# One block for the second feed-forward and the attention over gathered keys

### Which function is being tuned?

```python
# second layer's feed-forward
h = shift_token(x); h = (h - mu) / jnp.sqrt(var + 1e-05) * lg + lb
a, g = jnp.split(h @ w1 + b1, 2, axis=-1)
x = x + (a * jax.nn.gelu(g, approximate=False)) @ w2 + b2
# attention over gathered keys
_, idx = jax.lax.top_k(I, kk)
key_c = (c_kv @ W_uk)[bi, idx]; value = (c_kv @ W_uv)[bi, idx]
query_c, query_r = c_q @ W_uq, _pope(c_q @ W_qr, angles_q)
key_r = _pope((x @ W_kr)[bi, idx], angles_k)
scores = (einsum('bhld,bhlkd->bhlk', q_c, k_c) + einsum('bhld,blkd->bhlk', q_r, key_r)) * scale
attn = jax.nn.softmax(scores, axis=-1)
out = einsum('bhlk,bhlkd->bhld', attn, v) @ W_out
```

### What was edited?

`bridge` is gone as a block. Its functions move into `attend` unchanged but for the buffers' names, and each engine's calls of both stand in one order. The buffers of both are views of one tile, `late`. Waits are added where a block's end stood before. The calls that follow the shared part are reordered too, and the spinning matmuls change place. In the core of the diff, calls of `bridge` and the functions that moved are left out:

```diff
+    late = sb("late", [P, 20, L])
+    V = late[:, 0:4, :].rearrange("p n t -> p (n t)").rearrange("p (a u d) -> p a u d", a=2, u=8)
+    PT = late[:, 4:12, :].rearrange("p n t -> p (n t)").rearrange("p (a q w s) -> p a q w s", a=2, q=4, w=NW_T)
+    SC = late[:, 12:20, :].rearrange("p n t -> p (n t)").rearrange("p (a q w s) -> p a q w s", a=2, q=4, w=NW_T)
+    hTb, sqb, lnb, hnb, x2b = (late[:, n, :] for n in range(5))
+    glb, hidb = late[:, 5:7, :], late[:, 7:10, :]
+    soft = late[:, 12:16, :].rearrange("p (c a) t -> p c a t", c=2)
+    prod, prodb = late[:, 16:18, :], late[:, 18:20, :]
...
             def gather(n):
+                if n < 2:
+                    pe.wait_ge(*a.soft_ready(b, 1))
...
             def local_scores(i):
                 rS.start(pe, b, f"s{i}", a.jprob_ready, i + 1)
+                if i == 0:
+                    pe.wait_ge(*a.soft_ready(b, 2))
+                    pe.wait_ge(*a.hid_ready(b, 3 * LAYERS))
+                    pe.wait_ge(*a.content_kept(b, 2))
+                    pe.wait_ge(*a.qb_ready(b, 2))
...
+            def fill(count):
+                pe.wait_ge(*a.kept_sine0(b, QTR * TILES // 2))
+                spin(nc, k, k.PS[:, 4, :], count)
...
+            rope_queries(0)
+            centre()
+            content_queries(0)
+            rope_queries(1)
+            variance()
             gather(0)
             gather(1)
-            local_scores(0)
+            content_queries(1)
+            up(0)
             gather(2)
             gather(3)
+            up(1)
+            up(2)
+            down()
+            turn_values(0, 0)
+            local_scores(0)
             far_scores(0)
             gather(4)
             gather(5)
-            turn_values(0, 0)
             turn_values(0, 1)
...
             gather(8)
+            gather(9)
             probs_T(0, 2)
             probs_T(0, 3)
-            gather(9)
+            gather(10)
+            gather(11)
             turn_values(1, 0)
             turn_values(1, 1)
-            gather(10)
-            gather(11)
+            local_scores(2)
             weigh(0)
+            far_scores(2)
+            project_out(0)
             gather(12)
-            project_out(0)
+            turn_back(0)
             gather(13)
-            turn_back(0)
-            local_scores(2)
             probs_T(1, 0)
...
-            far_scores(2)
+            gather(14)
             weigh(1)
-            gather(14)
+            gather(15)
             project_out(1)
-            gather(15)
+            local_scores(3)
             turn_back(1)
-            local_scores(3)
+            far_scores(3)
             probs_T(2, 0)
-            far_scores(3)
...
             turn_values(3, 0)
+            weigh(2)
             turn_values(3, 1)
-            weigh(2)
-            spin(nc, k, k.PS[:, 4, :], 8)
-            spin(nc, k, k.PS[:, 4, :], 9)
+            fill(8)
+            fill(9)
+            fill(3)
             project_out(2)
...
-            spin(nc, k, k.PS[:, 4, :], 3)
             weigh(3)
...
         def _(sp):
             load_idx(2)
             load_idx(3)
+            swap_queries()
             load_idx(4)
             load_idx(5)
             if b < B - 1:
+                sp.wait_ge(*a.x2_ready(b, LAYERS))
...
         def _(act):
+            exp_ln_table()
+            shift_x1()
+            magnitude(0)
+            exponential(0)
+            logarithm(0)
+            square_centred()
+            magnitude(1)
+            log_variance()
+            inverse_std()
             keep_content(0)
+            exponential(1)
             keep_content(1)
+            logarithm(1)
+            gelu(0)
+            keep_queries(0)
+            keep_queries(1)
             keep_content(2)
+            gelu(1)
+            gelu(2)
             keep_content(3)
+            gate()
+            exp_ln_table()
+            keep_values(0, 0)
             keep_content(4)
...
         def _(dve):
+            shift_x1()
             one_hots(0)
             one_hots(1)
+            softplus(0)
+            turn_rope(0)
+            sum_rope(0)
+            norm_hidden()
             keep_rope(0)
+            one_hots(2)
             keep_rope(1)
-            one_hots(2)
             one_hots(3)
+            softplus(1)
+            hidden(0)
+            turn_rope(1)
+            sum_rope(1)
+            hidden(1)
+            local_products(0)
+            local_sums(0)
+            hidden(2)
+            local_products(1)
+            local_sums(1)
             keep_rope(2)
             keep_rope(3)
+            add_hidden()
             one_hots(4)
             one_hots(5)
...
+            join_max(2)
             gate_out(0)
+            add_residual(0)
+            one_hots(14)
+            one_hots(15)
+            join_recips(2)
             keep_rope(12)
```

More of the change, by code:

```diff
@@ L243, in __init__ @@
         self.qb_ready = sem("qb_ready", 2)
+        self.gate_ready = sem("gate_ready", 1)
         self.content_kept = sem("content_kept", 2)
@@ L1152, in _, with attend @@
             add_heads(1)
-def bridge(nc, b, k, scope):
-    F = mybir.dt.float32
-    ALU, ACT = mybir.AluOpType, mybir.ActivationFunctionType
+def attend(nc, b, k, scope):
+    F, BF, FH = mybir.dt.float32, mybir.dt.bfloat16, mybir.dt.float16
+    ALU, ACT, AX = mybir.AluOpType, mybir.ActivationFunctionType, mybir.AxisListType
     a, C, W = k.sems, k.C, k.W
@@ L1162, in sb @@
         return k.sb(f"{name}_{b}", shape, dt, scope)
[L1163 to L1166, removed]
+    QTR = FAR // RB
+    NF = TILES * QTR
+    COLS = SLOTS + P
+    onehot = sb("onehot", [P, 2, TILES, RB * P], BF)
+    KC, KA, KS = (sb(n, [P, 2, 8, GR, FAR]) for n in ("KC", "KA", "KS"))
+    late = sb("late", [P, 20, L])
[6 more added lines that the diff above has]
+    prod, prodb = late[:, 16:18, :], late[:, 18:20, :]
+    nmax, bias, rsum, rrec = (sb(n, [P, 2, 4, NW_T]) for n in ("jmax", "jbias", "jsum", "jrec"))
+    OT, fT, o_sb = sb("OT", [P, 2, P]), sb("fT", [P, P])[:, :], sb("o_sb", [P, 2, D])
+    rS, rG, rX, rY, rZ, rW, rU = k.rS, k.rG, k.rX, k.rY, k.rZ, k.rW, k.rU
     last_layer = LAYERS - 1
+    S4 = k.PS[:, 0:4, :].rearrange("p q (w s) -> p q w s", w=NW_T)
     def tile(i):
@@ L1188, in per_head, with quarter, unit_bank, gathered @@
         return x.rearrange("p a (h t) -> p a h t", h=4)
+    def quarter(q):
+        return slice(32 * q, 32 * q + 32)
+    def unit_bank(n):
+        return ((k.Wb, rW), (k.Ub, rU))[n % 2]
+    def gathered(n):
+        return k.PS[:, 4 + n % 2, :]
+    def by_token(part):
+        return part.rearrange("p (r t g) -> p t g r", r=RB, g=GR)
+    def kept(K, n):
+        i, q = n // QTR, n % QTR
+        return K[:, i % 2, :, :, q * RB:(q + 1) * RB]
     with nc.Block() as block:
@@ L1218, in centre @@
                 rY.start(pe, b, "centred", a.hn_ready, LAYERS)
-                mm(k.Y[:, 0, :], C("centre"), hTb[:, :], start=True, stop=True).then_inc(rY.full, 1)
+                mm(k.Y[:, 0, :], C("centre"), hTb, start=True, stop=True).then_inc(rY.full, 1)
             def variance():
@@ L1223, in variance @@
                 rY.more(b, "var")
-                mm(k.Y[:, 1, :], C("mean_ones"), sqb[:, :], start=True, stop=True).then_inc(rY.full, 1)
+                mm(k.Y[:, 1, :], C("mean_ones"), sqb, start=True, stop=True).then_inc(rY.full, 1)
             def up(j):
@@ L1229, in up @@
                 rY.start(pe, b, f"up{j}", a.hid_ready, 3 * last_layer + j + 1)
-                mm(k.Y[0:n, 0, :], W("w1", at + HID, n), hnb[:, :], start=True, stop=True).then_inc(rY.full, 1)
+                mm(k.Y[0:n, 0, :], W("w1", at + HID, n), hnb, start=True, stop=True).then_inc(rY.full, 1)
                 rY.more(b, f"up{j} linear")
-                mm(k.Y[0:n, 1, :], W("w1", at, n), hnb[:, :], start=True, stop=True).then_inc(rY.full, 1)
+                mm(k.Y[0:n, 1, :], W("w1", at, n), hnb, start=True, stop=True).then_inc(rY.full, 1)
             def down():
@@ L1240, in down @@
                 last.then_inc(rU.full, 1)
[L1242 to L1376, removed]
-                dve.wait_ge(*a.gelu_ready(b, 3 * last_layer + j + 1))
-                ve.scalar_tensor_tensor(hidb[0:n, j, :], k.Y[0:n, 1, :], W("b1a", 3 * last_layer + j, 1, rows=n),
-                                        glb[0:n, j % 2, :], ALU.add, ALU.mult).then_inc(a.hid_ready.sem, 1)
-            def add_hidden():
-                dve.wait_ge(rU.full, rU.nth(b, "down"))
-                ve.scalar_tensor_tensor(x2b[:, :], k.Ub, W("b2", last_layer, 1), k.x1b, ALU.add,
-                                        ALU.add).then_inc(a.x2_ready.sem, 1)
-            shift_x1()
-            softplus(0)
-            norm_hidden()
-            local_products(0)
-            turn_rope(0)
-            hidden(0)
-            sum_rope(0)
-            softplus(1)
-            hidden(1)
-            turn_rope(1)
-            sum_rope(1)
-            local_sums(0)
[L1398 to L1401, removed]
```

(195 more changed lines are left out.)

### What did one profiled run look like?

The page is one execution under the profiler, slowest core; times in us unless marked ns, Lnnn a source line. Parts: engine busy times, 40 slices in busy tenths (PEclk is TensorE's granted clock), DMA queues, the critical chain, the costliest instruction groups (busy, mean ns, idle before and its releaser), DMA issues. The chain is left out here.

```text
span 1070.4 us, 34483 instructions
## 1 busy us (share of the span) xinstructions
PE 862.9 (81%) x15108; PEld 551.0 (51%) x15108; DVE 601.0 (56%) x1183; ACT 547.7 (51%) x1570; POOL 268.8 (25%) x192
## 2 busy tenths in 40 slices
PE   3788988788689898788778887879777889887885
PEld 1355365576336246367534535637652653654763
DVE  2633895782162596675325279567425328956732
ACT  1255566344545555535635566625454545653545
POOL 0320760021032273011113147001014206700210
PEclk9989989999898998989988999999998799899998
DMA  7000101520010010232001010142001001014200
GB/s 275 21 17 1 30 8 23 111 63 9 6 36 1 11 26 19 44 89 48 6 15 27 1 30 7 23 90 66 23 7 23 17 1 31 7 23 90 64 18 7
DMA packets 80166, 37.76 MB, mean 35 GB/s; under 512 B 70864, under 2 KB 74960, under 8 KB 79696
## 3 DMA queue, kind: packets, MB, share of 16 engines
q1 hardware_dynamic: 80016, 35.55, 13.8%
HBM read 24.92 MB, written 1.18 MB: 24 GB/s over the span
## 5 line engine op out<-in xcount | busy, mean ns | idle before, releaser
L1671 POOL TENSOR_TENSOR SC<-SC,jrec 128x1024 f32<-128x1024 f32 x24 | 46.4, 1955 | 384.2 <-DVE jrec L1820 384.2
L1471 PE MATMUL PS<-onehot,CX 128*32 128x256 bf16 x3840 | 118.9, 277 | 20.5 <-DVE onehot L1798 13.0
L1471 PEld LDWEIGHTS PS<-onehot,CX 128*32 128x32 bf16 x3840 | 100.4, 98 | 35.9 <-issue 30.0
L759 ACT ACTIVATE S<-PS,nmax 128x128 f32<-128x128 f32 x256 | 89.9, 384 | 35.7 <-DVE nmax L1003 35.6
L1798 DVE TENSOR_SCALAR onehot<-idxb,consts 128x1024 bf16<-128x1024 f16 x160 | 84.7, 583 | 21.1 <-DMA idxb<-idx_scratch 13.9
L677 POOL TENSOR_TENSOR S<-S,rrec 128x1024 f32<-128x1024 f32 x32 | 60.5, 1897 | 112.5 <-DVE rrec L1008 112.5
L972 DVE SCALAR_TENSOR_TENSOR parts<-PS,qk_scale,consts 128x1024 f32<-128x1024 f32 x64 | 78.5, 1278 | 14.4 <-PE PS L415 11.8
L463 PE MATMUL PS<-kN,qT 32*64 32x128 f32 x2048 | 78.8, 296 | 7.3 <-DVE qT L997 4.1
L463 PEld LDWEIGHTS PS<-kN,qT 32*64 32x64 f32 x2048 | 61.8, 144 | 31.6 <-issue 11.8
L1716 ACT ACTIVATE PT<-PS 128x512 f32<-128x512 f32 x64 | 35.9, 595 | 79.9 <-PE PS L1526 79.8
L1726 ACT ACTIVATE OT<-PS 32x64 f32<-32x64 f32 x256 | 55.0, 215 | 34.9 <-PE PS L1542 31.9
(11 more groups left out here) (228 smaller groups left out, 1766.0 us busy)
## 6 DMA issues: line engine op xcount, KB each, us to landing
idxb<-idx_scratch SPq DMA_DIRECT2D x64, 256.0 KB, 3.9
v<-v SPq DMA_DIRECT2D x56, 128.0 KB, 2.3
consts<-consts_dram SPq DMA_DIRECT2D x1, 2291.5 KB, 8.7
qs<-qa SPq DMA_DIRECT2D x32, 64.0 KB, 2.3
wts<-weights_dram SPq DMA_DIRECT2D x1, 1536.0 KB, 17.0
x_next<-x_dram SPq DMA_DIRECT2D x4, 256.0 KB, 5.2
out<-o_sb SPq DMA_DIRECT2D x16, 64.0 KB, 1.5
wts<-weights_dram SPq DMA_DIRECT2D x1, 682.0 KB, 10.6
```

Source lines behind the costliest of these rows:

```text
L759: last = op(S[:, i, h, :], reg[:, h // 4, (h % 4) * P:(h % 4 + 1) * P], ACT.Exp, bias=nmax[:, i, h:h + 1], accum_out=rsum[:, i, h:h + 1])
L1471: last = mm(bank[quarter(q), kind * 256:(kind + 1) * 256].rearrange("p (n t) -> p n t", t=16), k.CX[:, j, part, kind * 32:(kind + 1) * 32] ...
L1671: nc.gpsimd.tensor_tensor(part, part, scale.unsqueeze(2).broadcast_to([P, 4, COLS]), ALU.mult).then_inc(a.jnormed.sem, 1)
```

### What were the times without the change?

| | |
|---|---|
| median of three runs | 1087.89 us (1083.23 to 1096.93) |
| the profiled execution's own time | 1072.23 us |
| its span | 1070.4 us |
| mean granted TensorE clock | 0.946 |
| TensorE busy (matmul) | 862.9 us, 81% |
| VectorE busy | 601.0 us, 56% |
| ScalarE busy | 547.7 us, 51% |
| GpSimd busy | 268.8 us, 25% |

### Did it help?

Run time went down by 4.0%.

The kernel with one block takes 1041.14 us (median of six runs, 1034.64 to 1042.29) against 1085.15 us of the kernel before, run beside it (six runs, 1078.39 to 1096.93). The ratio is 0.9598, 95% interval 0.9558 to 0.9638: faster by 4.0%.

What follows compares the result with a forecast made beforehand. The prediction took a chain between engines to bound the seam, with VectorE the pace after the change. 4 passes x 9 us = 36 us, from 1087.89 to about 1052 us; predicted 1051 us, between 1034 and 1072 us.

Steps and rivals of the forecast that it cites:

- the seam: Stretch between feed-forward and attention blocks, once in each of four passes, where a chain hopping between engines sets the pace.
- 9 us in each of four passes: At the seam: far scores of tile 0 start near 449 us instead of 457.84 us in the second pass.
- VectorE as the pace of the seam: After the change VectorE sets the pace between the blocks, with local sums ending near 447 us as before.
- 5 us of one-hots and key products: At the seam: about 5 us of attention work that joins VectorE's order.
- 19 us of VectorE work: At the seam: the 19 us VectorE already has in this stretch, before the added calls.
- the two key copies of the forecast: On VectorE behind the local sums, the last calls before far scores of tile 0 start near 449 us.
- The end of a block: Between feed-forward and attention: the change removes this boundary; no size of its own was given.
- The strongest way to the slower side: Clock falls before the gathers, stays 0.50 for 27 us: some 20 us lost a pass, 1130 us; slower-by-over-2% chance 0.04.
- The tail counted as nothing: End of a pass, small steps after the last scores: reordering them counted as no gain.

### Why was the prediction right?

**Main cause.** The kernel is faster because the front of the gathering (four index loads, four one-hots, four gathers and their key copies) now runs while the feed-forward's chain is under way, where it had stood in a row behind it. With one block and the new order of the rest kept, but the seam's calls in their old order, so that these stand behind the feed-forward again, the kernel took 1076.0 us in place of 1041.1. With only the first two one-hots and the next index loads put early, it took 1066.9 us. So one-hots, gathers and key copies make some 26 us of those 35 (the feed-forward's own calls and its nine spinning matmuls went back to their old places with them, and what these are worth alone was not tried). Indices that are there in time make the other 9 by the medians, which the spread of the runs does not resolve; the seams of the single traces split into 21 and 17 us. The kernel with these calls back in a row was itself 13 us faster than the kernel before, 1076.0 against 1089.0 us (0.9871, interval 0.9792 to 0.9949): this part of the gain has another source, and it is not shown in full.

**The sum.** The forecast was 9 us in each of four passes, 36 us, all of it at the seam, and 1051 us. Measured from the first softplus to the scores of tile 0, the seam went from 30.4, 34.4, 33.4 and 33.8 us to 24.5, 24.5, 25.2 and 22.5 us: 8.8 us a pass, 35.3 us in sum, of a span that shrank by 37.7 us. The 9 us were worked out from the second pass alone, the one with the lowest clock in its seam (0.88). That pass gained 9.9 us and the others 5.9, 8.1 and 11.3, so that the mean came this close is in part luck. The medians, taken with the kernel before beside them, differ by 44.0 us; the forecast's 36 us were counted from 1087.89.

**VectorE as the pace of the seam.** The forecast let VectorE set the pace up to the far scores of tile 0 and put their start at 449 us, 19.0 us behind the first softplus at 430.0. The pace held: in the second pass after, VectorE is busy 15.8 of the first 16 us, and the far scores start 19.1 us behind the softplus. The working behind the number holds less well. The forecast added 5 us of one-hots and key products to 19 us of VectorE work; in the trace before, VectorE is busy 15.0 us from the softplus to the end of the local sums, and 19.8 us up to the far scores with those 5 us already counted. The local sums end 16.9 us behind the softplus, against 17.4 before: the added calls fill a wait for ScalarE's gelu, and the sum into `x2b` now stands behind the local sums.

```profile
436.43 0.75 DVE L1378 SCALAR_TENSOR_TENSOR hidb<-PS,wts,glb 128x512 f32<-128x512 f32 x1 [2.12 <-ACT glb L1296]
```

The last 2.2 us are not the two key copies of the forecast, which are done at 441.2 us, but TensorE's local scores, which run from 440.05 to the far scores at 442.10. That the start fits within 0.1 us is in part luck.

**The end of a block.** The forecast named its removal first among what the change does. Alone it did not shorten the seam: with one block and the seam's calls in their old order the seam took 32.2 us in a pass at a clock of 1.00, against 30.4 us before. The first one-hots come 0.96 us earlier there, but the fourth only 0.3 us, since it waits 1.26 us for its indices where it had waited 0.32. That kernel's 13 us on the kernel before can be in part the new order of the calls behind the seam, which it had too (worth about 4 us by the medians, see below). The rest of them is open: two blocks with the new order were not run, so a small share of the end of the block is not ruled out. An index load takes 3.9 us in the median from issue to landing, and it can go out only once a one-hot has freed its buffer:

```profile
idxb<-idx_scratch SPq DMA_DIRECT2D x64, 256.0 KB, 3.9
```

The Trainium skill's page "SBUF — State Buffer" (The DMA setup-cost knee) gives a transfer a fixed cost of about 2 us plus its bytes at 436 GB/s; for 256 KB that would be an estimate of 2.6 us, and the trace's 3.9 us is above it.

**The clock.** The strongest way to the slower side was that the clock falls before the gathers and stays at 0.50 for 27 us behind them. It did not come. In the profiled execution after, the mean clock of the seam is 1.00 in all four passes. Only at the end of the third, at 698.24 us, does it fall, and not for long:

```profile
698.24:702.24 4.00, 4.00 (x96) 3.13 (x88) 3.81 (x6) 0.38 (x1) 0.00 (x0) 0.60 0.19 45
702.24:706.24 4.00, 3.72 (x108) 2.85 (x100) 1.74 (x5) 3.73 (x16) 0.00 (x0) 1.00 0.39 89
```

Nor was the drop of before a large part of what was gained. With 14 spinning matmuls more in each pass, put into the seam of the kernel before, the clock held 1.00 there in passes 1, 2 and 4. Their seams then took 30.4, 31.7 and 32.5 us, in place of 30.4, 34.4 and 33.8, and the change brings them to 24.5, 24.5 and 22.5 us, at 1.00 too. So of the 9.9 and 11.3 us gained in passes 2 and 4 the clock makes 2.7 and 1.3 us. For pass 3 it is open, since there the drop turned up earlier in the seam. The kernel with these spinning matmuls took 1.0001 of the time of the kernel before, with an interval of 0.9965 to 1.0038; in its trace the clock fell elsewhere, to 0.67 from 460 to 464 us in the second pass for instance.

**The tail counted as nothing.** In the traces the reordered calls gain 7.6 us between the scores of tile 0 and of tile 3 and lose 4.3 us behind them: the scores of tile 3 are ready earlier, and the chain of small steps behind them (exps, norms, transposes, output) gets a little longer. With the old order of these calls and the new seam the kernel took 1045.7 us, 4.5 us above the full change, with overlapping intervals. Counting it as nothing missed a few microseconds in the direction of the result.

### What carries over to other kernels?

Where two stages follow each other and the first is a chain between engines, look for work of the second that depends on nothing in the first, and put it into each engine's order inside the chain's waits; joining the stages into one block without that left the seam as long as it was here. A load that waits for its buffer is part of the chain: put what frees the buffer early, so that the load lands while other work runs. Price the merged stretch by the engine that then has the most work, call by call, and follow the chain to its last step: here VectorE set the pace up to the local sums, and TensorE's local scores the last 2 us.

### What did the runs show of the hardware?

TensorE stops for a moment in the middle of the far scores of tile 0, with no releaser that the profile shows: 2.38, 2.40 and 3.34 us in the first three passes after. The third, on TensorE's timeline:

```profile
693.55 0.69 PE L1322 MATMUL PS<-KS,qs 32*32 32x128 f32 x31
...
697.58 0.50 PE L1322 MATMUL PS<-KS,qs 32*32 32x128 f32 x29 [3.34 <-issue]
```

These stops are not new. The kernel before has them at the far scores of tile 0 too, 2.03, 1.76 and 1.67 us in its passes 2 to 4, and both kernels have shorter ones in far scores and gathers of other tiles. The second pass before:

```profile
462.63 0.43 PE L1502 MATMUL PS<-KA,qa 32*32 32x128 f32 x3 [2.03 <-issue]
```

While the stop of the second pass after lasts, the DMA engines move 179 GB/s (443 to 447 us), index loads for the most part. In the fourth pass, where the seam is shortest (22.5 us), the far scores run through and a stop of 1.92 us comes behind them, before the next gather, where the maximum over the scores does not wait for it.

What these stops wait for was not tried, but the traces give a hint. Among the DMA queues the profile lists one named `q8 instruction`, with 120 packets of about 16 KB in the span before. At the stops named here, in the four passes after and in passes 2 to 4 before, a packet of this queue falls into the stop or into the 2 us ahead of it each time, for instance between 444 and 445 us at the stop that ends at 446.46. That TensorE waits there for its next instructions, while the index loads keep the DMA engines busy, would fit; no run shows it.
